# Set-up loads on two DMA queues, alternating bank pairs in the last pair's tail, and the third stage's first inputs loaded during the second

### What does this kernel compute?

```python
x = x + window_attention(_gn(x))   # 7x7 windows, 4 heads, relative bias, qkv and output projection
x = x + conv3x3(_gn(x)) @ W        # 64 -> 64 channels, SAME padding
x = x + focal_modulation(_gn(x))   # below
x = x + nearest_code(_gn(x))       # 512 codes of 64 numbers: argmin of the distance, then the code's row

def focal_modulation(x):           # out_f = 64 (q) + 64 (ctx) + 4 (gates)
    y = x @ Wf + bf
    q, ctx, gates = y[..., :64], y[..., 64:128], y[..., 128:]
    ctx_all = 0
    for l, k in enumerate((k0, k1, k2)):         # depthwise 3x3, 5x5, 7x7
        ctx = gelu(dwconv_same(ctx, k))
        ctx_all += ctx * gates[..., l:l+1]
    ctx_all += gelu(mean(ctx, (1, 2))) * gates[..., 3:]
    x_out = layernorm(q * (ctx_all @ Wh + bh)) * gamma + beta
    return x_out @ Wp + bp
```

### What was edited?

The 60 small loads are dealt in turn to ScalarE's queue and SyncE's queue, 30 each; on ScalarE they stand ahead of the activation that splits the taps. For the last pair alone, convolution steps and context groups of odd number use banks 2 and 3 (`score_bank`) in place of 4 and 6, and a step waits for the step before the previous one. The third stage's `x_in` and `g_in` are allocated before the second stage; pair 0's `x_in` is loaded ahead of channel 60 of the second stage, and the first 59 of the 64 channels of its `g_in` after channel 61. The third stage begins with a load of the other five.

```diff
             @block.scalar
             def _(act):
+                act.wait_ge(zeros_set, 1)
+                for dst, src in LOADS[0::2]:
+                    with nc.allow_non_contiguous_dma("small weights, once"):
+                        act.dma_start(dst, src).then_inc(w_in2, 16)
                 act.wait_ge(taps_in, 16)
                 act.activation(taps_parts[:, 0, :], taps[:], ACT.Copy).then_inc(taps_hi, 1)
...
                 sp.dma_start(taps[:], a["taps"].rearrange("c r z -> c (r z)")).then_inc(taps_in, 16)
                 sp.wait_ge(zeros_set, 1)
-                for dst, src in LOADS:
+                for dst, src in LOADS[1::2]:
                     with nc.allow_non_contiguous_dma("small weights, once"):
                         sp.dma_start(dst, src).then_inc(w_in, 16)
...
-                pe.wait_ge(w_in, 16 * len(LOADS))
+                pe.wait_ge(w_in, 16 * len(LOADS[1::2]))
+                pe.wait_ge(w_in2, 16 * len(LOADS[0::2]))
...
+            def tail_banks(n, spare):
+
+                return score_bank if spare and n % 2 else tail_bank
+
...
-                def conv(t, p, lo=0, hi=KS * KS):
+                def conv(t, p, lo=0, hi=KS * KS, spare=False):
 
                     n = NCONV * t + p
                     if lo == 0:
                         pe.wait_ge(conv_ready, n + 1)
-                        if p > 0:
+                        if spare and p == 1:
+                            pe.wait_ge(s_taken, 4 * ROWS)
+                            pe.wait_ge(o_taken, ROWS)
+                        elif spare and p > 1:
+                            pe.wait_ge(conv_taken, n - 1)
+                        elif p > 0:
                             pe.wait_ge(conv_taken, n)
...
-                                ins = pe.matmul(tail_bank[block][C * half:C * half + C, 0:ROWPOS], w_conv[p_in, tap, :],
+                                ins = pe.matmul(tail_banks(p, spare)[block][C * half:C * half + C, 0:ROWPOS], w_conv[p_in, tap, :],
...
-                def context(t, g):
+                def context(t, g, spare=False):
                     if g == 0:
                         pe.wait_ge(conv_taken, NCONV * (t + 1))
-                    else:
+                    elif not spare:
                         pe.wait_ge(ctx_taken, NFG * t + g)
+                    elif g > 1:
+                        pe.wait_ge(ctx_taken, NFG * t + g - 1)
...
-                    conv(LAST, p)
+                    conv(LAST, p, spare=True)
                 for g in range(NFG):
-                    context(LAST, g)
+                    context(LAST, g, spare=True)
...
+        x_in = sb("x_in3", [128, NPOS])
+        g_in = sb("g_in", [RPW, C, 2, RP])
...
+        G_EARLY = C - 5
...
+                sp.dma_start(x_in[:], resid_d[0]).then_inc(x_loaded, 16)
                 for k in range(C - 4, C):
                     channel(k, k % 2, C - 1 - k)
+                    if k == C - 3:
+                        for b in (0, 1):
+                            sp.wait_ge(gated_stored[b], 16 * ((G_EARLY + 1 - b) // 2 + 1))
+                        sp.dma_start(g_in[:, 0:G_EARLY, :, :].rearrange("p c b j -> p c (b j)"),
+                                     gated_d[0:G_EARLY, :, 0:2, :].rearrange("c p b j -> p c (b j)")).then_inc(g_early, 16)
                 store(C - 1, 1)
                 for b in (0, 1):
                     sp.wait_ge(gated_stored[b], 16 * (C // 2 + 1))
+                sp.wait_ge(g_early, 16)
...
-                load(0)
+                sp.dma_start(g_in[:, G_EARLY:C, :, :].rearrange("p c b j -> p c (b j)"),
+                             gated_d[G_EARLY:C, :, 0:2, :].rearrange("c p b j -> p c (b j)")).then_inc(g_loaded, 16)
                 sp.wait_ge(x_ready, NCH)
                 load(1)
```

More of the change, by code:

```diff
@@ L161, in build @@
             w_in = sem("w_in")
+            w_in2 = sem("w_in2")
             masks_set = sem("masks_set")
@@ L304, in link @@
                     v.wait_ge(chain, n)
-                v.wait_ge(w_in, 16 * len(LOADS))
+                v.wait_ge(w_in, 16 * len(LOADS[1::2]))
+                v.wait_ge(w_in2, 16 * len(LOADS[0::2]))
                 v.wait_ge(masks_set, 1)
@@ L760, in context @@
                             p = slice(C * image, C * image + C)
-                            ins = pe.matmul(tail_bank[image][0:RPW, FC * (j - FG * g):FC * (j - FG * g) + FC],
+                            ins = pe.matmul(tail_banks(g, spare)[image][0:RPW, FC * (j - FG * g):FC * (j - FG * g) + FC],
                                             x_n[p, RPW * j:RPW * j + RPW], w_ctx[p, :], start=True, stop=True)
@@ L884, in conv_input, with convolved @@
                                     halves[:, 0:1], rstd[:], ALU.subtract, ALU.mult).then_inc(conv_ready, 1)
-                def convolved(t, p):
+                def convolved(t, p, spare=False):
                     v.wait_ge(conv_done, NCONV * t + p + 1)
@@ L890, in convolved @@
                     first = half(x, t, lo, lo + ROWPOS)
-                    v.scalar_tensor_tensor(first, tail_bank[0][:, 0:ROWPOS], conv_bias[:], first, ALU.add, ALU.add)
+                    v.scalar_tensor_tensor(first, tail_banks(p, spare)[0][:, 0:ROWPOS], conv_bias[:], first, ALU.add, ALU.add)
                     second = half(x, t, lo + ROWPOS, lo + 2 * ROWPOS)
@@ L894, in convolved @@
                         p_out, p_in = (slice(C * i, C * i + C) for i in (image, 1 - image))
-                        ins = v.scalar_tensor_tensor(second[p_out], tail_bank[1][p_in, 0:ROWPOS], conv_bias[p_in],
+                        ins = v.scalar_tensor_tensor(second[p_out], tail_banks(p, spare)[1][p_in, 0:ROWPOS], conv_bias[p_in],
                                                      second[p_out], ALU.add, ALU.add)
@@ L922, in context @@
                     for image in (0, 1):
-                        src = tail_bank[image][0:RPW, 0:FC * FG].rearrange("p (j c) -> p j c", j=FG)
+                        src = tail_banks(g, spare)[image][0:RPW, 0:FC * FG].rearrange("p (j c) -> p j c", j=FG)
                         v.tensor_tensor(ctx_t[:, :, image, PADJ + FG * g:PADJ + FG * g + FG].rearrange("p c j -> p j c"),
@@ L1031, in _ @@
                 for p in range(NCONV):
-                    convolved(LAST, p)
+                    convolved(LAST, p, spare=True)
                     conv_stats_of(LAST, p)
@@ L1037, in _ @@
                 for g in range(NFG):
-                    context(LAST, g)
+                    context(LAST, g, spare=True)
+        x_in = sb("x_in3", [128, NPOS])
+        g_in = sb("g_in", [RPW, C, 2, RP])
+        x_loaded = sem("x_loaded3")
+        g_loaded = sem("g_loaded")
+        g_early = sem("g_early")
+        G_EARLY = C - 5
         with ExitStack() as ph:
@@ L1328, in build @@
             BATCHES, TURNS = NT // BT, NT // YT + 1
-            x_in = sb("x_in3", [128, NPOS], ctx=ph)
             x = sb("x3", [128, 2, NPOS], ctx=ph)
-            g_in = sb("g_in", [RPW, C, 2, RP], ctx=ph)
             g_c = sb("g_c", [128, CH], ctx=ph)
@@ L1361, in build @@
             VAR0 = YT * 2 * C
-            x_loaded = sem("x_loaded3")
-            g_loaded = sem("g_loaded")
             g_turned = sem("g_turned")
```

### Where does the old version spend its time?

How to read it: one execution, slowest core, us unless ns; L and a number is a source line. 1 busy time by engine, 2 the same in 40 slices (tenths; PEclk the granted TensorE clock), 3 DMA queues, 4 the chain that set the end, 5 groups by cost and what they waited for, 6 DMA issues and landing times. The chain is left out here.

```text
span 4531.0 us, 101973 instructions
## 1 busy us (share of the span) xinstructions
PE 3807.7 (84%) x37625; PEld 2312.4 (51%) x37625; DVE 3606.1 (80%) x7244; ACT 2157.2 (48%) x4132; POOL 2119.4 (47%) x1521
## 2 busy tenths in 40 slices
PE   3788888888888888859999999878788888888874
PEld 2555555555555555537777777633333333343331
DVE  4688888888788888747888888749988898888986
ACT  2665566566666556504444444344344443444431
POOL 2544444444444444400000000028888888888887
PEclk8688888888888888869999999989988998899986
DMA  2003333333333332425555554423443334433332
GB/s 60 16 34 71 74 74 74 69 67 73 72 71 69 70 70 66 85 52 136 140 135 134 139 137 132 120 37 61 80 70 74 60 60 80 69 74 61 60 61 46
DMA packets 623253, 355.01 MB, mean 78 GB/s; under 512 B 555008, under 2 KB 583680, under 8 KB 616576
## 3 DMA queue, kind: packets, MB, share of 16 engines
q1 hardware_dynamic: 509952, 323.92, 29.1%
q0 software_dynamic: 112896, 25.74, 6.5%
HBM read 241.46 MB, written 151.46 MB: 87 GB/s over the span
## 5 line engine op out<-in xcount | busy, mean ns | idle before, releaser
L1725 POOL DMA_INDIRECT y_out<-codes_d,code x768 | 1197.4, 1559 | 276.2 <-issue 188.9
L1159 PE MATMUL psum<-lev_hi,mats 112*112 112x448 f32 x2560 | 791.1, 391 | 33.2 <-DVE lev_lo L1274 29.0
L1540 PE MATMUL psum<-codes,x_s 64*128 64x512 f32 x1536 | 503.3, 736 | 219.0 <-DVE code L1824 214.2
L525 POOL TENSOR_TENSOR prob<-prob,inv 113x784 f32<-113x784 f32 x256 | 384.8, 1504 | 608.5 <-DVE inv L864 608.4
L525 POOL TENSOR_TENSOR prob<-prob,top 113x784 f32<-113x784 f32 x256 | 407.8, 1593 | 366.2 <-DVE top L853 366.2
L1824 DVE FIND_INDEX8 code<-best,psum 128x8 uint32<-128x512 f32 x784 | 533.9, 689 | 0.0
L1159 PEld LDWEIGHTS psum<-lev_hi,mats 112*112 112x112 f32 x2560 | 451.1, 178 | 147.9 <-issue 33.9
L1817 DVE MAX8 best<-psum 128x8 f32<-128x512 f32 x784 | 504.4, 683 | 25.6 <-PE psum L1543 22.8
L745 PE MATMUL psum<-x_pad,w_conv 64*64 64x392 f32 x4608 | 451.5, 531 | 57.6 <-issue 52.4
L1159 PE MATMUL psum<-lev_lo,mats 112*112 112x448 f32 x1280 | 497.8, 389 | 0.0
L1716 POOL TENSOR_TENSOR norm<-spread,minus_half 128x1 f32<-128x1 f32 x16 | 18.2, 1138 | 1015.1 <-DVE spread L143 1015.1
(11 more groups left out here) (184 smaller groups left out, 7256.5 us busy)
## 6 DMA issues: line engine op xcount, KB each, us to landing
bands_d<-parts_d SPq DMA_DIRECT2D x56, 756.0 KB, 11.1
mats<-bands_d SPq DMA_DIRECT2D x128, 245.0 KB
ctx_d<-ctx_t SPq DMA_DIRECT2D x16, 1792.0 KB, 11.2
x_in<-in_x SPq DMA_DIRECT2D x16, 1568.0 KB, 6.7
resid_d<-x SPq DMA_DIRECT2D x16, 1568.0 KB, 6.0
gated_d<-acc SPq DMA_DIRECT2D x64, 392.0 KB, 2.9
x_in<-resid_d SPq DMA_DIRECT2D x16, 1568.0 KB, 6.7
g_in<-gated_d SPq DMA_DIRECT2D x16, 1568.0 KB, 15.1
```

The source lines that it names most:

```text
L525: pool.tensor_tensor(rows, rows, by[b][:, HSC * h:HSC * h + HSC].unsqueeze(2) .broadcast_to([LN, HSC, TOK]), op).then_inc(done, 1)
L1159: ins = pe.matmul(bank[NB * l + h][0:RPW, 0:IH * RP], mats[l][b][:, part, o, :], x, start=(o == 0 and n == 0), stop=(o == NMAT[l] - 1 and ...
L1540: pe.matmul(banks[m], x_s[g % 2][p, k, :], codes[p, :], start=True, stop=False)
L1725: pool.indirect_dma_start(dst, None, codes_d, bass.IndirectOffsetOnAxis(ap=code[j % RING][m][:, 0:1], axis=0), compute_op=ALU.add).then_in ...
```

### How long did it take before?

| what | value |
|---|---|
| time, median of 3 runs | 4528.81 us (4524.59 to 4530.31) |
| profiled execution: time / span | 4532.78 us / 4531.0 us |
| granted TensorE clock, mean | 0.875 |
| busy: PE, DVE, ACT, POOL | 84%, 80%, 48%, 47% of the span |
| set-up ends (first image load of stage one issued) | 52.73 us |
| last pair's first convolution starts, last context group taken | 1952.98 us, 2014.95 us |
| second stage's last store issued, third stage's first load issued | 2930.65 us (end of the issue), 2933.68 us |

### Did it help?

New time over old: 0.9914, so faster.

| | before | after |
|---|---|---|
| median time | 4529.56 us (4524.59 to 4531.44, 4 runs) | 4485.52 us (4483.8 to 4490.2, 4 runs) |
| ratio after / before | 1 | 0.9914 (95% interval 0.9902 to 0.9927) |
| span of the profiled execution | 4531.0 us | 4488.5 us |

By the ratio the change is worth 0.86%, that is 39 us (33 to 44). The two profiled executions differ by 42.5 us. Cut at the same points, they show where these lie. Each stretch ends where the next begins.

What follows compares the result with a forecast made beforehand. The prediction took set-up, last pair's tail and third-stage start as unoverlapped, so savings there come off the end one for one. 13 + 13 + 12 = 38 us gave 4491 us, 0.8% faster, range 4481 to 4503.

Steps and rivals of the forecast that it cites:

- 13 + 13 + 12: Microseconds saved at the set-up, the last pair's tail and the third stage's start, summing to 38 us.
- The three places: Set-up, last pair's tail and start of the third stage, where the forecast said nothing overlaps the work.
- the one-for-one saving: At those three places, time taken off was said to come off the end of the kernel one for one.
- The set-up, said to save 13 us: Opening block with the small loads: forecast to end near 39.6 us instead of 52.73.
- two queues end the issue of 60 loads near 19 us: Set-up: two queues of 30 loads, if ScalarE issues as fast as SyncE, instead of ending at 36.24 us.
- the split of the taps comes late: Set-up: ScalarE's split stands behind its loads, at 19 us, then takes 2.72 us, with 6.54 us on POOL.
- the store of the taps would then start at 28.7 us and itself end the set-up: Set-up: store of parts_d, at 41.87 us before; the block ends 10.86 us after its issue, near 39.6 us.
- The tail, said to save 12 us of waits and 1 us of clock: Last pair: a second bank pair removes PE's waits for DVE, 6.2 + 5.9 us; 1 us allowed for clock.
- The term that was mis-sized is the clock: Last pair's tail: an unbroken PE may be granted its full clock earlier, allowed 1 us.
- The third stage's start, said to save 12 us: PE's 14.40 us wait for g_in shrinks to five channels' load, over 2 us with the fixed part.
- The forecast's rival: Slower, about 4534 us: 21 us of early transfers delay the second stage's last channels; slower by over 0.2% given 0.02.
- Its other half, queues that hinder each other: Same rival, set-up: the queues serialise, so the taps' store slips to 45.5 us (+3.7).

### Why the prediction came out, and which of its terms were off

The main cause of the 39 us (by the ratio; 44 us by the medians): at three places where nothing ran beside the critical path, waits were taken away, and at one of them, the last pair's convolutions, a lower clock with them, and what was taken away came off the end. Timed alone, the two-queue loads gave 7.1 us, the alternating bank pairs 17.3 us and the early loads 12.4 us, by the medians against 4526.20 us; the sum is 36.8 us, with an interval of some 6 us to either side of each. The profile of the whole change gives 9.7, 17.0 and 12.6 us for the three stretches, 39.3 us. The forecast was 38 us, as 13 + 13 + 12, and two of these terms had the wrong size, by 3.3 and 4 us in opposite directions. The three places and the one-for-one saving were right; that the sum came this close is in part luck.

*The set-up, said to save 13 us, saved 9.7.* That two queues end the issue of 60 loads near 19 us held: 20.15 us, each queue at some 0.6 us for a load, no slower than one alone. That the split of the taps comes late, behind ScalarE's loads, was right as well. But the split ended later than forecast, and so did the subtraction on GpSimd that follows it, at 30.84 us instead of 28.3: the loads ended at 20.15 and not at 19, and ScalarE's table load of 1.28 us, which the sum leaves out, came behind them. The step that failed was the next: that the store of the taps would then start at 28.7 us and itself end the set-up, 10.86 us later. That store stands in SyncE's program behind the store of the code rows, which VectorE makes. It was issued at 32.21 us and landed 9.2 us later, at 41.4, before VectorE's last operation ended at 42.35 us; VectorE still ended the set-up (the next block's first memset on it comes 0.68 us after its last operation's end, before and after). The set-up did end 10.84 us after the store's issue, but both follow VectorE's row of operations: with the split moved ahead, the end came 10.85 us after an issue at 26.11, the store having landed at 35.3. What the forecast did not see is that this late subtraction (6.56 us) now runs beside VectorE's folding: VectorE's square of the codes started 0.5 us after it and ended 0.55 us behind it, 6.59 us instead of 0.67. With the split moved ahead of most of ScalarE's loads the square took 0.67 us again and the set-up ended 6.1 us sooner, at 36.96 us instead of 43.05. The Trainium skill, page "SBUF — State Buffer", section "SBUF: two separate sides", states that VectorE and GpSimd share a port pair, and that a VectorE operation with two SBUF inputs and a GpSimd operation that reads SBUF exclude each other, the later one waiting until the earlier has finished. The trace agrees: the square has two SBUF inputs, and its end follows the end of the subtraction by 0.55 us, in both kernels profiled that have the two side by side, while VectorE's two copies out of PSUM just before it, beside the same subtraction, took 0.69 and 0.21 us, as in the kernel before.

*The tail, said to save 12 us of waits and 1 us of clock, saved 17.* The waits were right: 6.2 us between convolutions and 6.0 us between context groups. The term that was mis-sized is the clock: 3.5 us instead of 1. Before, the granted clock fell to 1.2 GHz in the middle of the second and the third convolution, 1.0 and 1.3 us after their start and each behind a wait of 2.06 or 2.07 us, and these took 7.85 us where one at full clock took 6.11. The other 1.3 us, which the sum leaves out, are busy time that unbroken work saves at the same clock: 0.5 us in the convolutions (5.93 us each in a row) and 0.8 us in the context groups. That it is the idle time and not the banks was tried: with one bank pair and the waits for VectorE kept, but filled with matmuls that nobody reads, the clock stayed at 2.4 GHz and a convolution took those 6.11 us. The trace of before held the sign of this: of the three convolutions behind a wait, two ran at a mean clock of 0.81 and one at 1.00. The Trainium skill, page "TensorE: Matmul & The Clock Gate", section "A second HAM failure mode: psum-queue depth-cycling", describes such a pattern, a TensorE that idles briefly and often while it goes round its PSUM banks, with the clock swinging between its two levels. The trace agrees in two of the three convolutions behind a wait; the fourth convolution kept 1.00 behind a wait as long. In the context groups no gain of clock is seen: they ran at 0.50 with waits and without.

*The third stage's start, said to save 12 us, saved 12.6.* The last five channels took 2.24 us to land instead of 14.40 for all. The forecast's rival, that 21 us of early transfers would hold up the second stage, had no effect: that stage took 904.24 us with them and 903.94 without, and 904.26 with the early loads alone; the two early transfers landed 10.7 and 11.4 us after their issue, some 45 and 17 us before the stage's last store had been issued. Its other half, queues that hinder each other, did not occur either.

*What stays open* is the rest of the difference of the two profiled executions: 5.4 us less in the attention of stage one, 1.9 us more from the third stage's first matmul to the end. Neither is shown to come from the change: over the seven kernels profiled here, which all do the same work in the attention, that stretch took 1888 to 1900 us, 1891.80 with the set-up as before and only the bank pairs changed, and the third stage's end from pair 1's load took 1523 to 1527 us. Runs of the kernel before spread over 20 us as well (4515.94 to 4535.53). What moves these stretches from one execution to the next was not tried, nor what makes the clock fall behind one wait of about 2.07 us and not behind another.

### What carries over to other kernels?

A short wait on an engine that is alone on the critical path costs more than itself where it lets TensorE's clock fall (here up to 1.7 us on top of 2.07): read the granted clock inside the next piece of work, not only the wait. When work is taken off one queue and put on another, look at what stood behind it there (here the split of the taps) and at what that now runs beside. A store that seems to set an end may only follow the engine that its queue waits for: check which of them the next block's first instruction waited for.

### What did the runs show of the hardware that was not expected?

ScalarE's queue issues DMAs while ScalarE computes: in the run with the split moved ahead, loads were issued from 8.86 to 11.35 us and on, during an ACTIVATE from 8.86 to 11.58 us, and the last load of that queue was issued at 19.82 us; with the split behind all the loads it was issued at 19.81 us. Idle times of 2.06 to 2.07 us on TensorE between the last pair's convolutions were followed by a fall of the granted clock to 0.50 in seven of nine cases, over three kernels, 0.5 to 1.3 us into the next convolution; in the kernel before it was back at 1.00 some 4.4 and 4.7 us after that start. In the other two cases it stayed at 1.00. A VectorE operation of 0.67 us was recorded as 6.59 and 6.80 us when it began while GpSimd ran a 6.56 us operation on SBUF.
